# Attention one unit ahead of the FFN instead of two, in an eight-core transformer block

## The edit

FFN f now runs with unit f + 1: its q, k, v in the first product, its attention in the first part of the second product, with 2 (at some beats 4, at the first 12) matmuls of w2 in each beat; then wo with 2 matmuls of w2 for each of its tiles, then the layer norm of that unit under the rest of w2. Only one attention and one q, k, v remain in the front. The buffer of the normalized input is single. The two LN sums become two 64-column tiles in one PSUM bank, with statistics on 64 partitions each and two more small steps of ScalarE. The last tile of w2 contracts over 128 rows, of which the last ones are zero, instead of 42. The sums for the output go in other pieces, with another order of chunks, through the buffer of w_out, and start with unit 6.

```diff
+def beat_w2(g, b):
+    p, tt = divmod(b, nst(g))
+    if b == 0:
+        return 12
+    return 4 if p >= 1 and tt in (1, 2) else 2
...
-FIN = [2, 0, 3, 1]
+FIN = [0, 1, 3, 2]
...
-    t.matmul(b[0], k.ones[:], k.stgF[:, n % 2, kt, :], start=kt == 0, stop=kt == 7)
-    t.matmul(b[1], k.ones[:], k.sqb(n, kt), start=kt == 0, stop=kt == 7).then_inc(k.mm_l, 1)
+    t.matmul(b[0:64], k.ones[:, 0:64], k.stgF[:, kt, :], start=kt == 0, stop=kt == 7, tile_position=(0, 0))
+    t.matmul(b[64:128], k.ones[:, 0:64], k.sqb(kt), start=kt == 0, stop=kt == 7, tile_position=(0, 64)).then_inc(k.mm_l, 1)
...
-    ins = t.matmul(k.psF[:, m % 2, :], k.wring(n)[0:ln, j * 128:(j + 1) * 128], k.hid(j)[0:ln, :], start=j == 0, stop=j == NJ - 1)
+    ins = t.matmul(k.w2bank(m), k.wring(n)[:, j * 128:(j + 1) * 128], k.hid(j), start=j == 0, stop=j == NJ - 1)
...
+    for b in range(17):
+        if b < 16:
+            pe_s(k, t, 0, b // 4, b % 4)
+        if b >= 4:
+            pe_ssm(k, t, b - 4)
+        if b >= 1:
+            pe_av(k, t, 0, (b - 1) // 4, (b - 1) % 4)
...
+    for kt in range(8):
+        pe_ln(k, t, 0, kt)
+    for n in range(17, 32):
         pe_ssm(k, t, n)
...
     for f in range(NU):
-        g = f + 2
+        g = f + 1
         for j in range(NJ):
             pe_w1(k, t, f, j)
-            if f + 1 < NU and 1 <= j <= 4:
-                pe_ln(k, t, f + 1, 2 * j - 2)
-                pe_ln(k, t, f + 1, 2 * j - 1)
-            if g < NU and 6 <= j < 18:
-                pe_qkv(k, t, g, j - 6)
-            if g < NU and 8 <= j < 16:
-                pe_tp(k, t, g, j - 8)
+            if g < NU and 3 <= j < 15:
+                pe_qkv(k, t, g, j - 3)
+            if g < NU and 5 <= j < 13:
+                pe_tp(k, t, g, j - 5)
+        i = 0
         if g < NU:
-            ns, per = nst(g), per_beat(g)
-            for b in range(4 * ns + 1):
-                if b < 4 * ns:
-                    pe_s(k, t, g, b // ns, b % ns)
-                for i in range(per * b, per * b + per):
+            ns = nst(g)
+            for b in range(4 * ns):
+                pe_s(k, t, g, b // ns, b % ns)
+                for _ in range(beat_w2(g, b)):
                     pe_w2(k, t, f, i)
+                    i += 1
                 if b >= 1:
                     pe_av(k, t, g, (b - 1) // ns, (b - 1) % ns)
-            for i in range(per * (4 * ns + 1), 8 * NJ):
+            pe_w2(k, t, f, i)
+            pe_w2(k, t, f, i + 1)
+            i += 2
+            pe_av(k, t, g, 3, ns - 1)
+            for _ in range(14):
                 pe_w2(k, t, f, i)
+                i += 1
             for m in range(8):
                 pe_wo(k, t, g, m)
-        else:
-            for i in range(8 * NJ):
                 pe_w2(k, t, f, i)
+                pe_w2(k, t, f, i + 1)
+                i += 2
+            for _ in range(6):
+                pe_w2(k, t, f, i)
+                i += 1
+            for kt in range(8):
+                pe_ln(k, t, g, kt)
+        for n in range(i, 8 * NJ):
+            pe_w2(k, t, f, n)
```

VectorE's order behind wo (ScalarE's follows it):

```diff
+            dve_ln_sq(k, v, g, 6)
+            dve_ln_sq(k, v, g, 7)
+            dve_ln_var(k, v, g)
+            for m in range(done, 5):
                 dve_res(k, v, f, m)
-            for m in range(8):
-                dve_wo(k, v, g, m)
+            dve_ln_nb(k, v, g)
+            dve_ln_t(k, v, g, 0)
+            dve_ln_t(k, v, g, 1)
+            dve_res(k, v, f, 5)
+            for kt in range(2, 5):
+                dve_ln_t(k, v, g, kt)
+            dve_res(k, v, f, 6)
+            for kt in range(5, 8):
+                dve_ln_t(k, v, g, kt)
+            dve_res(k, v, f, 7)
...
+def act_ln_nb(k, a, n):
+    a.wait_ge(k.v_nb, n + 1)
+    a.activation(k.nbias()[64:128], k.nbias()[0:64], AF.Copy).then_inc(k.a_nb, 1)
```

More of the change, by code:

```diff
@@ L209, in __init__ @@
         self.ld_tab = sem('ld_tab')
-        self.ld_fin = sem('ld_fin')
+        self.ld_fin = [sem(f'ld_fin{i}') for i in range(2)]
         self.st_fin = sem('st_fin')
@@ L302, in wout @@
     def wout(self, kt):
-        o = 6144 + kt * 512
+        if kt < 4:
+            return self.woA[:, kt, :]
+        o = 8192 + (kt - 4) * 512
         return self.big[:, o:o + 512].bitcast(BF16)
@@ L351, in qn, with sqb, lnt @@
[L351 to L364, removed]
+    def sqb(self, kt):
+        return self.tmp[:, kt * 256:kt * 256 + 256].bitcast(BF16)
+    def lnt(self, kt):
+        o = (kt % 2) * 512
+        return self.tmp[:, o:o + 512]
@@ new lines, in rstd, with nbias, rt, qsq @@
+    def rstd(self):
+        return self.tmp[:, 1024:1536]
+    def nbias(self):
+        return self.tmp[:, 1536:2048]
+    def rt(self, o, n):
+        return self.tmp[:, 2048 + o:2048 + o + n].bitcast(BF16)
+    def qsq(self, i):
+        return self.rt((i % 2) * 256, 256)
+    def qn(self):
+        return self.rt(512, 256)
+    def qt1(self):
+        return self.rt(768, 256)
+    def qt2(self):
+        return self.rt(1024, 256)
+    def qp(self, i):
+        return self.rt(1280 + (i % 2) * 256, 256)
@@ L367, in qbank @@
     def qbank(self, g, i):
-        return self.psF[:, i % 3, :] if g < 2 else self.psX[:, i % 3, :]
+        return self.psF[:, i % 3, :] if g == 0 else self.psX[:, i % 3, :]
     def wqkv0(self, r):
-        return self.stgF[:, 0].rearrange('p k n -> p (k n)') if r == 2 else self.wq[:, r, :]
+        return self.stgF[:].rearrange('p k n -> p (k n)') if r == 2 else self.wq[:, r, :]
     def tbank(self, g):
-        return (self.psF if g < 2 else self.psX)[:, 3, 0:256].bitcast(BF16)
-    def abank(self, g, p, e):
-        return self.psF[:, 2 + e, :] if g >= 2 and p % 2 == 1 else self.psX[:, 2 + e, :]
+        return (self.psF if g == 0 else self.psX)[:, 3, 0:256].bitcast(BF16)
@@ L381, in prob, with abank, w2bank @@
+    def abank(self, p, e):
+        return self.psF[:, e, :] if p % 2 == 1 else self.psX[:, 2 + e, :]
+    def w2bank(self, m):
+        return self.psF[:, 3 - m % 2, :]
     def prob(self, s):
@@ L421, in sp_wq @@
     l = g // NC
[L422 to L426, removed]
+    if r == 0 and g == 1:
+        s.wait_ge(k.mm_q, 4)
         s.wait_ge(k.pc_wqo[0][0], 16)
+    if r == 0 and g >= 2:
+        s.wait_ge(k.mm_q, g * 12)
+    if r == 1:
+        s.wait_ge(k.mm_o, g * 8)
     if r == 2:
@@ L446, in wq_ready @@
 def wq_ready(k, g, r):
-    if g < 2 and r < 3:
+    if g == 0 and r < 3:
         return k.ld_wd[r], 64
     if r % 2 == 1:
-        return k.ld_wq[1], 16 * (max(g - 1, 0) * 2 + r // 2)
-    return k.ld_wq[0], 16 * ((g - 2) * 2 + r // 2 + 1)
+        return k.ld_wq[1], 16 * (2 * g + r // 2)
+    return k.ld_wq[0], 16 * (2 * (g - 1) + r // 2 + 1)
 def sp_tab(k, s, g):
@@ L482, in sp_w @@
             s.wait_ge(k.pc_w2[l][m // 4], 16)
+        if f == 0 and m < 4:
+            s.wait_ge(k.v_pad, 4)
         o = l * W2PN + m * W2MN
@@ L528, in sp_program @@
         sp_wq_keep(k, s, r)
[L529 to L532, removed]
+    sp_wq(k, s, 0, 3)
+    sp_wq(k, s, 1, 0)
+    for n in range(24):
         sp_ssm_store(k, s, n)
+    s.wait_ge(k.mm_x, NT)
+    sp_w(k, s, 0)
+    sp_w(k, s, 1)
+    for n in range(24, 32):
+        sp_ssm_store(k, s, n)
+    sp_wq(k, s, 1, 1)
     s.wait_ge(k.mm_y, 32)
     s.wait_ge(k.g_y, 32)
-    s.wait_ge(k.a_app, 8)
-    for n in range(4):
-        sp_w(k, s, n)
+    sp_w(k, s, 2)
+    sp_w(k, s, 3)
     for f in range(NU):
-        g = f + 2
-        if g < NU:
-            sp_wq(k, s, g, 1)
+        g = f + 1
         for r in range(30):
@@ L547, in sp_program @@
             if g < NU:
-                if r == 9:
+                if r == 7:
                     sp_wq(k, s, g, 2)
-                if r == 13:
+                if r == 11:
                     sp_wq(k, s, g, 3)
-                if r == 17 and g + 1 < NU:
+            if g + 1 < NU:
+                if r == 17:
                     sp_wq(k, s, g + 1, 0)
-                if r == 18 and g + 1 < NU:
+                if r == 18:
                     sp_tab(k, s, g + 1)
+                if r == 28:
+                    sp_wq(k, s, g + 1, 1)
+            if f == NU - 2 and 2 <= r < 6:
+                sp_out_sum(k, s, 0, r - 2)
             if f == NU - 1:
                 if 2 <= r < 6:
[L558 to L562, removed]
+                    sp_out_sum(k, s, 1, r - 2)
+                if 20 <= r < 24:
+                    sp_out_sum(k, s, 3, r - 20)
     for m in range(8):
@@ L655, in pe_av @@
     t.wait_ge(k.v_mk, s + 1)
[L656 to L662, removed]
+    if tt == 0 and p == 1 and g >= 1:
+        t.wait_ge(k.v_gate, g * NJ - 1)
+    if tt == 0 and p >= 2:
+        t.wait_ge(k.v_od, g * 4 + p - 1)
     pr = k.prob(s)
@@ L733, in pe_w2 @@
     n = f * 30 + NJ + m
-    ln = JLN[j]
     if j == 0:
         t.wait_ge(k.ld_w[n % 4], w_count(n))
-        if m < 2:
-            t.wait_ge(k.v_gate, f * NJ + 21)
-        else:
+        if m == 0:
+            t.wait_ge(k.v_gate, f * NJ + 20)
+        elif m >= 2:
             t.wait_ge(k.v_res, f * 8 + m - 1)
```

(309 more changed lines are left out.)

274 lines of the change are left out of this document (72 added, 202 removed).

## What the kernel has to compute

```python
xn = layernorm(x)                         # x: (8, 2048, 1024)
x = x + ssm(xn) + ffn(xn)                 # two branches
ssm(x):  y = scan(tanh(a), b * x); return y @ w_out.T + b_out
ffn(x):  for l in range(2):               # two layers
    h = shift_token(x)
    q, k, v = split(h @ wqkv[l])          # 8 heads of 64; l2norm, rotary
    o = local_attention(q, k, v)          # windows of 512, look back one
    x = x + o @ wo[l]
    h = layernorm(shift_token(x)) * lg + lb
    a, g = split(h @ w1[l] + b1)          # hidden size 2730
    x = x + (a * gelu(g)) @ w2[l] + b2
```

## The kernel as it stood

| | before |
|---|---|
| median of 3 runs | 1506.23 us (1505.12 to 1732.5) |
| profiled execution, its time | 1505.32 us |
| its span, slowest core (all: 1491.4 to 1503.7) | 1503.7 us |
| TensorE busy | 1395.3 us (93%) |
| VectorE busy | 702.0 us (47%) |
| ScalarE busy | 622.8 us (41%) |
| GpSimd busy | 305.9 us (20%) |
| DMA over the span | 165 GB/s |

### Profiler output for the unedited kernel

One profiled execution on the slowest core, in us unless ns is written; L12 is line 12 of the kernel. 1 busy time (PEld: TensorE's weight loads), 2 busy tenths in 40 slices (PEclk: granted clock), 3 DMA queues, 4 the chain that ended last, 5 costly groups with the idle time before them and its releaser, 6 DMA issues.

```text
span 1503.7 us, 21783 instructions; the slowest of 8 cores (1491.4 to 1503.7 us)
## 1 busy us (share of the span) xinstructions
PE 1395.3 (93%) x6848; PEld 620.1 (41%) x6848; DVE 702.0 (47%) x1310; ACT 622.8 (41%) x878; POOL 305.9 (20%) x247
## 2 busy tenths in 40 slices
PE   4678875999999999999999999999999999969999
PEld 2433332444444434444444444443444444424443
DVE  3877663364345634463436434562446334361221
ACT  6765463525533353424352463435352553210210
POOL 3665440131003110121003100210012001465200
PEclk9989997999999999999999999999999999989999
DMA  9899999867954599558985699553345426856965
GB/s 210 200 149 161 131 137 169 168 180 175 174 144 128 178 170 176 142 152 189 177 188 154 166 169 185 140 157 129 107 116 154 122 91 182 226 184 209 256 176 186
DMA packets 83295, 248.29 MB, mean 165 GB/s; under 512 B 12912, under 2 KB 17392, under 8 KB 79600
## 3 DMA queue, kind: packets, MB, share of 16 engines
q1 hardware_dynamic: 57616, 189.55, 44.2%
q0 software_dynamic: 24848, 56.89, 27.5%
q10 hardware_dynamic: 720, 0.46, 0.1%
HBM read 275.43 MB, written 54.79 MB: 220 GB/s over the span
## 4 chain that ended last, share of the span: by engine, by line
PE 80%; DMA 6%; DVE 5%; issue 4%; ACT 3%; POOL 2%; ACTq 0%; DVEq 0%; SPq 0%; POOLq 0%
PE psF L743 21%; PE psF L723 18%; PE psF L726 18%; PE psX L616 8%; PE psX L679 3%; DMA big<-w_b 3%; PE psX L648 3%; PE psX L667 2%; PE psF L667 2%; DMA big<-x 1%; POOL big L1517 1%; DMA ssm<-big 1%; DMA ssm<-gel 1%; PE psF L593 1%; PE psF L717 1%
## 5 line engine op out<-in xcount | busy, mean ns | idle before, releaser
L723 PE MATMUL psF<-stgF,big 128*128 128x512 bf16 x1344 | 322.4, 383 | 30.7 <-DMA big<-w_b 17.0
L743 PE MATMUL psF<-big 128*128 128x512 bf16 (+1 forms) x1408 | 338.2, 381 | 0.0
L726 PE MATMUL psF<-stgF,big 128*128 128x512 bf16 x1344 | 318.5, 380 | 0.0
L1291 DVE SCALAR_TENSOR_TENSOR big<-psF,cols,gel 128x512 bf16<-128x512 f32 (+1 forms) x176 | 132.1, 750 | 372.3 <-PE psF L726 249.4
L944 ACT ACTIVATE tmp<-psX,ebias 128x1024 bf16<-128x1024 f32 (+3 forms) x152 | 159.0, 1046 | 150.7 <-PE psX L648 150.3
L977 ACT ACTIVATE gel<-psF,cols 128x512 bf16<-128x512 f32 x168 | 114.6, 682 | 223.5 <-PE psF L723 221.7
L723 PEld LDWEIGHTS psF<-stgF,big 128*128 128x128 bf16 x1344 | 129.9, 98 | 182.5 <-issue 39.5
L743 PEld LDWEIGHTS psF<-big 128*128 128x128 bf16 (+1 forms) x1408 | 124.4, 97 | 179.0 <-issue 58.5
L726 PEld LDWEIGHTS psF<-stgF,big 128*128 128x128 bf16 x1344 | 131.9, 98 | 160.2 <-issue 3.0
L1260 DVE TENSOR_TENSOR tmp<-tmp,mask 128x256 bf16<-128x256 bf16 (+1 forms) x152 | 56.3, 371 | 202.2 <-ACT tmp L944 201.8
L1476 POOL TENSOR_SCALAR ri<-ss 128x8 f32<-128x8 f32 x64 | 16.4, 256 | 655.4 <-DVE ss L1217 655.4
(11 more groups left out here) (129 smaller groups left out, 1353.3 us busy)
## 6 DMA issues: line engine op xcount, KB each, us to landing
big<-w_b SPq DMA_DIRECT2D x336, 256.0 KB
big<-w_b SPq DMA_DIRECT2D x64, 672.0 KB
wq<-wqo_b SPq DMA_DIRECT2D x25, 1024.0 KB, 7.7
w_b<-w1p POOLq DMA_DIRECT2D x8, 2752.0 KB, 77.3
w_b<-w2p POOLq DMA_DIRECT2D x4, 2752.0 KB, 52.2
big<-x SPq DMA_DIRECT2D x16, 512.0 KB, 6.9
wq<-xT POOLq DMA_DIRECT2D x4, 2048.0 KB, 19.2
out<-u SPq DMA_DIRECT2D x12, 512.0 KB, 7.6
```

The lines of the kernel that those rows point to most:

```text
L723: ins = t.matmul(k.psF[0:ln, b + 1, :], w[:, (8 + kt) * ln:(9 + kt) * ln], k.stgF[:, f % 2, kt, :], start=kt == 0, stop=kt == 7)
L726: ins = t.matmul(k.psF[0:ln, b, :], w[:, kt * ln:(kt + 1) * ln], k.stgF[:, f % 2, kt, :], start=kt == 0, stop=kt == 7)
L743: ins = t.matmul(k.psF[:, m % 2, :], k.wring(n)[0:ln, j * 128:(j + 1) * 128], k.hid(j)[0:ln, :], start=j == 0, stop=j == NJ - 1)
L1291: v.scalar_tensor_tensor(k.hid(j)[0:ln, :], k.psF[0:ln, 2 * (j % 2), :], k.cols[0:ln, col:col + 1], k.gel[0:ln, j % 2, :], ALU.add, ALU.mu ...
```

## Timing with the edit

New time over old: 1.0516, so slower.

The changed kernel is slower: 1582.55 us (median; 1580.66 to 1584.4) against 1505.67 us of the kernel before, run beside it. The ratio is 1.0516, 95% interval [1.0494, 1.0538]. Runs of either kernel in which one die's cores ran slower are left out of every ratio.

The account below looks back on a forecast made before the run. It took TensorE, busy 93% of the span, as the bound. 1504 - 81 + 45 - 12 - 15 + 93 - 10 = 1524 us for the profiled run; forecast 1522 us, between 1488 and 1552.

Parts of the forecast that it names:

- the front: Before the first FFN: it would stream freely from 192 us instead of about 273, -81, with +45 where the work goes.
- the strongest way to a slower kernel: Weights' conversion fills the DMA engines, so the front shortens by no more than its leaving work: 1555 us; over 2% slower, 0.28.
- The beats: Attention beats wait for the exponential: 1.73 us each, 2.3 where two logarithms follow; a cost of 8 us per unit.
- The layer norm's wait: Under the rest of w2: 76 matmuls cover 16 us of a 22 us chain, leaving some 4.5 us open.
- Around wo: At the wo product behind the attention: 1.5 us stay open, part of the cost of +14 in six units.
- The sums in column tiles: The layer norm's sums, as two column tiles, should run side by side: -12 us.
- The gain at the end: In the last two units, where 15 of 100 us are idle, the output sums no longer hold TensorE: -15 us.
- small waits at unit turns: Between units: about 10 us of small waits go, -10.

## Afterwards

### Why the prediction was wrong

The forecast was 1522 us and no change; measured were 1582.55 and 5.2% slower. The change runs attention one unit ahead of the FFN instead of two, with two to four matmuls of the FFN's second product (w2) in each attention beat (scores, exponential, mask, weighted sum) and the layer norm under the rest of w2.

**The step that failed is the front.** The prediction had the first FFN stream freely from 192 us instead of 273, a gain of 81 us, against 45 us of work that moves out of the front. Part was a misread row: the 13.6 us wait for weights in the kernel before ends at 259.7 us, where the first matmul of the FFN starts, and doesn't begin there. The larger part was the 192, an estimate that gave the front 36 us more than the work that left it, while the windows of the kernel before already showed its DMA engines full (the last three numbers are the granted clock, the DMA share and GB/s):

```profile
200.00:225.00 25.00, 20.66 (x112) 8.47 (x110) 12.72 (x18) 15.91 (x23) 7.30 (x5) 1.00 1.08 137
225.00:250.00 25.00, 18.21 (x88) 7.64 (x85) 15.01 (x25) 12.71 (x18) 0.00 (x0) 0.93 1.02 149
```

In the changed kernel the first matmul of the FFN came at 211.3 us, and then FFN 0 took 34.6 us more than FFN 1, which makes a free start of about 246 us (the start it would have had with an FFN 0 as long as FFN 1). Reckoned alike, the kernel before has 259.7 + 2.9, about 263. The gain was 17 us, not 81. The prediction named a front that shortens by no more than its work as the strongest way to a slower kernel, at 1555 us; it shortened by much less than that. The proof that the DMA engines are the bound is the pair of runs without five of the six transfers that round layer 0's w1 and w2: the changed kernel fell from a ratio to the kernel before of 1.0516 to 1.0191, the kernel before only to 0.9875. In the changed kernel the scan branch's stores then landed in 1.7 us instead of 17.8. In that pair the free starts were 204 us (198.4, and an FFN 0 5.6 us longer than FFN 1) and 244, so even with the DMA engines relieved the front gained 40 us, near the 45 of its work, and not 81.

**The beats were sized right.** The prediction took 1.73 us per beat, 2.3 behind the logarithms, and 8 us of cost per unit; the trace has 1.81 and 2.38, and with the exponential halved the 20 beats of a full unit fell from 38.3 to 30.6 us. By that edit the changed kernel gained 3.0% (from 1.0516 to 1.0214 of the kernel before) and the kernel before nothing (0.9993). This was the largest single cost of the change, about 45 us. It couldn't be had by another sharing out alone: with four matmuls of the second product in every beat the waits for the exponential fell by 31 us, and 27 us of other waits came behind them (one profiled execution of 1589.9 us).

**The layer norm's wait was sized too high.** Forecast were 4.5 us per unit ahead of the next first product; the trace after has 1.0, here in the timeline of the first unit (L732 is the second product, L1169 a VectorE pass of the layer norm, L713 the next first product):

```profile
402.05 16.58 PE L732 MATMUL psF<-big 128*128 128x512 bf16 x76
...
408.40 0.69 DVE L1169 TENSOR_TENSOR tmp<-tmp 128x512 f32<-128x512 f32 x1
...
418.46 1.76 PE L713 MATMUL psF<-stgF,big 128*128 128x512 bf16 x7
...
421.24 0.38 PE L713 MATMUL psF<-stgF,big 128*128 128x512 bf16 x1 [1.02 <-ACT stgF L902]
```

A VectorE pass of the layer norm took 0.69 us here, and about 0.8 in the mean that the forecast took from the kernel before, which holds some passes of 2.4 us beside GpSimd's additions. Around wo, the product behind the attention, 1.5 us were forecast and 0.7 measured. Over seven units these two terms were about 30 us too high and hid part of the front's miss; that was luck.

**The sums in column tiles came as forecast**, some 1.7 us per unit. Both matmuls of a pair (L687 and L688) run at the same time:

```profile
400.44 0.38 PE L687 MATMUL psX<-stgF,ones 128*64 128x512 bf16 x1
400.44 0.38 PE L688 MATMUL psX<-tmp,ones 128*64 128x512 bf16 x1
400.66 0.38 PE L687 MATMUL psX<-stgF,ones 128*64 128x512 bf16 x1
400.66 0.38 PE L688 MATMUL psX<-tmp,ones 128*64 128x512 bf16 x1
```

The Trainium skill states it so (TensorEngine Tiling (Array Packing), "Key Properties"): different tiles can load weights and multiply in parallel. The trace agrees: a pair each 0.22 us, the time of one matmul.

**The gain at the end, 15 us, was given back.** FFN 6's gaps went, 12.5 us of them waits for VectorE, but the output sums now stand elsewhere. Beside them the beats of FFN 5 took 44.9 us and not 38.3, as VectorE's masks got slower, and FFN 7's first product took 81.0 us where it had been 74.2, with 5.6 us of waits, 2.5 of them for weights. That these gaps come from the loads of the output sums was not tested.

With 64 us more for the front, 15 for the end and 30 less for the layer norm and wo, the forecast of 1524 for the profiled run becomes 1573, an estimate; measured were 1579.1, and FFN 4 waited 6.6 us for weights. The 10 us forecast for small waits at unit turns weren't measured by themselves.

The main cause of the measured outcome is thus double: attention beats with too little TensorE work in them (about 45 us), and a front bound by DMA, which gave back 17 us for 45 us of work that it shed (about 30 us of the slowdown, by the two kernels without most of the rounding). With the exponential halved and that rounding left out at once the changed kernel stood at 0.9916 of the kernel before, 0.4% from what the kernel before reaches without the rounding.

### What to carry to other kernels

Work that overlaps needs cover for every chain under it: count the matmuls against the exponentials and the layer norm together, not one by one, and look at what each beat holds, since the second product of one unit here didn't cover both. Before a stage is credited with the time of the work that leaves it, find the resource that is full in it; here 45 us of TensorE work left a stage whose DMA share was 1.0, and only 17 us came. And read a wait's place in the timeline, not only its length, before it is put into a sum.

### What the runs showed of the hardware

VectorE operations with two inputs in SBUF became far slower beside GpSimd's additions. The mask of the attention beats (L1220; count, busy us, mean ns, idle before), between 517 and 555 us and between 1203 and 1248 us of the changed kernel, where GpSimd adds the output's terms in pieces of 2.2 us:

```profile
L1220 DVE TENSOR_TENSOR tmp<-tmp,mask 128x512 bf16<-128x512 bf16 x12 | 5.1, 425 | 17.7 <-ACT tmp L932 17.7
```

```profile
L1220 DVE TENSOR_TENSOR tmp<-tmp,mask 128x512 bf16<-128x512 bf16 x12 | 12.3, 1035 | 14.9 <-ACT tmp L932 14.9
L1515 POOL TENSOR_TENSOR u<-u,woA 128x1024 f32<-128x1024 f32 x4 | 8.7, 2181 | 1.3 <-DMA woA<-xT 1.2
```

In the kernel before, one layer-norm pass of 0.69 us took 2.43 beside such an addition, and the first product of FFN 6 then waited 5.4 us for a gate behind these passes; this is where its 12.5 us of waits for VectorE come from:

```profile
1311.74 0.69 DVE L1209 TENSOR_TENSOR tmp<-tmp 128x512 f32<-128x512 f32 x1
...
1315.01 2.33 POOL L1533 TENSOR_TENSOR wq<-wq,vx 128x1024 f32<-128x1024 f32 x1 [21.35 <-DMA wq<-xT]
1315.47 2.43 DVE L1209 TENSOR_TENSOR tmp<-tmp 128x512 f32<-128x512 f32 x1
...
1325.49 3.50 PE L723 MATMUL psF<-stgF,big 128*128 128x512 bf16 x8 [5.40 <-DVE big L1291]
```

The Trainium skill calls the port pair that the two engines share an exclusive lock, held for a whole instruction (SBUF — State Buffer, "SBUF: two separate sides"). The rows agree: the VectorE operation grows to about the length of the GpSimd one, 2.43 against 2.33 to 2.44 us.

The idle stretch in the front also cost clock: TensorE's granted clock was 0.64 between 225 and 250 us, where it was busy for 6.9 of 25 us, and a run of eight matmuls took 3.57 us right behind the 19.4 us wait for the third weight tile, as at 1.2 GHz; at 2.4 GHz, with a granted clock of 1.00, it took 1.89.
